# Two residual additions move from GpSimd to VectorE

### Which function is being tuned?

```python
x = x + _layernorm(linear_attention(_layernorm(x)))   # 16 heads of 8, causal, RoPE
x = x + _layernorm(ffn(_layernorm(x)))                # 2 layers, each:
#   x = x + local_attention(qkv(shift_token(x))) @ wo   (8 heads of 64, windows of 64)
#   h = layernorm(shift_token(x)) * lg + lb; a, g = split(h @ w1 + b1)
#   x = x + (a * gelu(g)) @ w2 + b2
```

### Which lines change?

The steps add_mid and add_out leave GpSimd's list and stand in VectorE's list directly behind the norms that they follow (norm_attn and norm_out). Their operands, shapes and types are the same, and the signals that ln_mid and the store wait for are now raised by VectorE. All other steps keep their order.

```diff
 "vector":
-  ... ln_attn:000 den:030 norm_attn:000 arope:011 ln_mid:000 ...
+  ... ln_attn:000 den:030 norm_attn:000 add_mid:000 arope:011 ln_mid:000 ...
-  ... norm_attn:010 ss:000 rope:000 arope:031 qslot:001 ss:010 ln_mid:010 ...
+  ... norm_attn:010 add_mid:010 ss:000 rope:000 arope:031 qslot:001 ss:010 ln_mid:010 ...
-  ... norm_attn:001 phi:031 sh:000 qslot:021 ln_mid:001 ...
+  ... norm_attn:001 add_mid:001 phi:031 sh:000 qslot:021 ln_mid:001 ...
-  ... norm_attn:011 gate:030 gate:040 gate:050 ln_mid:011 ...
+  ... norm_attn:011 add_mid:011 gate:030 gate:040 gate:050 ln_mid:011 ...
-  ... norm_out:000 o:121 w2:110 ln_out:010 norm_ffn:101 o:131 wo:121 norm_out:010 wo:131 ...
+  ... norm_out:000 add_out:000 o:121 w2:110 ln_out:010 norm_ffn:101 o:131 wo:121 norm_out:010 add_out:010 wo:131 ...
-  ... norm_out:001 w2:111 ln_out:011 norm_out:011
+  ... norm_out:001 add_out:001 w2:111 ln_out:011 norm_out:011 add_out:011
 "gpsimd":
-  ... r_attn:000 aq:030 add_mid:000 ar:001 ar:011 slots:030 r_mid:000 ...
+  ... r_attn:000 aq:030 ar:001 ar:011 slots:030 r_mid:000 ...
   (the other seven likewise)
@@ store
-                    sp.wait_ge(*pool_out.at(st))
+                    sp.wait_ge(*dve_out.at(st))
@@ ln_mid
-                    dve.wait_ge(*pool_xmid.at(st))
+                    dve.wait_ge(*dve_xmid.at(st))
@@ vector
+                def add_mid(st, b):
+                    dve.wait_ge(*dve_ln["attn"].at(st))
+                    dve.tensor_tensor(x_in[:, st.n, tiles(st), :], x_in[:, st.n, tiles(st), :],
+                                      att_rows[:, st.n, tiles(st), :], ALU.add).then_inc(dve_xmid.of(st), 1)
+                def add_out(st, b):
+                    dve.wait_ge(*dve_ln["out"].at(st))
+                    dve.tensor_tensor(x_in[:, st.n, tiles(st), :], x_fin[:, st.n, tiles(st), :],
+                                      x_in[:, st.n, tiles(st), :], ALU.add).then_inc(dve_out.of(st), 1)
@@ gpsimd
-                def add_mid(st): ...   (the same on pool)
-                def add_out(st): ...
```

More of the change, by code:

```diff
@@ L150 @@
         ln_in:011 phi:010 arope:020 qslot:000 den:010 phi:020 arope:030 mask:000 qslot:010 norm_in:011 den:020
[L151 to L164, removed]
@@ L165 @@
-        ln_ffn:101 gate:150 max:131 norm_out:000 o:121 w2:110 ln_out:010 norm_ffn:101 o:131 wo:121 norm_out:010 wo:131
-        h2t:101 sh:111 ln_ffn:111 gate:101 gate:111 norm_ffn:111 gate:121 h2t:111 w2:101 ln_out:001 gate:131 gate:141
-        gate:151 norm_out:001 w2:111 ln_out:011 norm_out:011
+        mask:010 phi:030 arope:001 qslot:020 ln_attn:000 den:030 norm_attn:000 add_mid:000 arope:011 ln_mid:000
+        qslot:030 mask:020 phi:001 norm_mid:000 mask:030 phi:011 den:001 arope:021 h:000 ln_attn:010 den:011
@@ new lines @@
+        norm_attn:010 add_mid:010 ss:000 rope:000 arope:031 qslot:001 ss:010 ln_mid:010 mask:001 norm_mid:010 rope:010
+        h:010 max:000 qslot:011 ss:020 rope:020 mask:011 max:010 o:000 ss:030 rope:030 o:010 wo:000 phi:021 max:020
+        ln_attn:001 den:021 wo:010 norm_attn:001 add_mid:001 phi:031 sh:000 qslot:021 ln_mid:001 ln_ffn:000 max:030
+        mask:021 norm_ffn:000 norm_mid:001 o:020 h2t:000 den:031 h:001 o:030 gate:000 gate:010 gate:020 qslot:031
+        ss:001 w2:000 rope:001 h:100 wo:020 mask:031 ss:100 rope:100 wo:030 ss:011 rope:011 rope:110 sh:010 max:100
@@ new lines @@
+        ln_ffn:010 ss:110 norm_ffn:010 max:001 ln_attn:011 o:100 h2t:010 norm_attn:011 add_mid:011 gate:030 gate:040
+        gate:050 ln_mid:011 max:011 w2:010 norm_mid:011 o:001 h:110 max:110 h:011 ss:120 rope:120 ss:021 rope:021
+        o:011 wo:100 rope:130 wo:001 ss:130 o:110 ss:031 wo:011 max:120 sh:001 rope:031 ln_ffn:001 max:021
+        norm_ffn:001 wo:110 h2t:001 sh:100 gate:001 gate:011 gate:021 max:130 w2:001 max:031 h:101 o:021 o:120 ss:101
+        rope:101 o:130 o:031 ss:111 wo:021 ln_ffn:100 rope:111 wo:120 norm_ffn:100 wo:031 max:101 sh:011 h2t:100
@@ new lines @@
+        ln_ffn:011 norm_ffn:011 wo:130 h2t:011 o:101 sh:110 gate:031 gate:041 gate:051 ln_ffn:110 w2:011 gate:100
+        h:111 gate:110 gate:120 norm_ffn:110 ss:121 max:111 rope:121 h2t:110 ss:131 o:111 wo:101 rope:131 gate:130
+        gate:140 max:121 wo:111 w2:100 ln_out:000 sh:101 ln_ffn:101 gate:150 max:131 norm_out:000 add_out:000 o:121
+        w2:110 ln_out:010 norm_ffn:101 o:131 wo:121 norm_out:010 add_out:010 wo:131 h2t:101 sh:111 ln_ffn:111 gate:101
+        gate:111 norm_ffn:111 gate:121 h2t:111 w2:101 ln_out:001 gate:131 gate:141 gate:151 norm_out:001 add_out:001
@@ L168 @@
+        w2:111 ln_out:011 norm_out:011 add_out:011
     """,
@@ L187 @@
         r_in:000 r_in:010 slots:000 ar:000 r_in:001 ar:010 future:000 aq:000 ar:020 r_in:011 aq:010 slots:010
[L188 to L196, removed]
+        tables:000 slots:020 ar:030 aq:020 lower:000 r_attn:000 aq:030 ar:001 ar:011 slots:030 r_mid:000 masks:000
+        aq:001 r_attn:010 slots:001 aq:011 slots:011 norms:000 normalize:000 r_mid:010 norms:010 normalize:010
+        slots:021 tables:100 ar:021 norms:020 normalize:020 ar:031 norms:030 normalize:030 r_attn:001 aq:021 shx:000
+        r_ffn:000 r_mid:001 slots:031 aq:031 lower:100 norms:001 normalize:001 norms:100 normalize:100 shx:010
+        norms:011 normalize:011 r_ffn:010 norms:110 r_attn:011 normalize:110 r_mid:011 norms:120 normalize:120
+        norms:021 normalize:021 norms:130 normalize:130 shx:001 r_ffn:001 norms:031 normalize:031 shx:100 norms:101
+        normalize:101 r_ffn:100 norms:111 shx:011 r_ffn:011 shx:110 normalize:111 r_ffn:110 norms:121 normalize:121
+        norms:131 normalize:131 shx:101 r_ffn:101 r_out:000 r_out:010 shx:111 r_ffn:111 r_out:001 r_out:011
     """,
@@ L404, in build @@
         pool_rstd = {k: signal(f"pool_rstd_{k}", n, SPANS, 2) for k, n in ln_kinds.items()}
-        pool_xmid = signal("pool_xmid", 1, SPANS)
-        pool_out = signal("pool_out", 1, SPANS)
+        dve_xmid = signal("dve_xmid", 1, SPANS)
+        dve_out = signal("dve_out", 1, SPANS)
         pool_ar = signal("pool_ar", 1, NT)
@@ L1246, in _ @@
                         "ln_ffn": (ln_ffn, None), "ln_out": (ln_out, None),
-                        "norm_out": (norm_out, None), "arope": (rope_linear, "aqkv"),
+                        "norm_out": (norm_out, None), "add_mid": (add_mid, None), "add_out": (add_out, None), "arope": (rope_linear, "aqkv"),
                         "phi": (phi_linear, None), "qslot": (slots_linear, "cu"), "den": (denominators, "cu"),
@@ L1277, in rstd @@
                                        ALU.pow).then_inc(pool_rstd[k].of(st), 1)
[L1279 to L1291, removed]
                 def rotate_linear(st):
@@ L1390, in normalize @@
                                                [P, HEADS, DH]), ALU.mult).then_inc(pool_qk.of(st), 1)
-                does = {"aq": divide_linear, "slots": slots_linear, "lower": lower_weights, "tables": turn_tables, "masks": turn_masks, "future": mask_future, "shx": unshifted, "add_mid": add_mid, "add_out": add_out,
+                does = {"aq": divide_linear, "slots": slots_linear, "lower": lower_weights, "tables": turn_tables, "masks": turn_masks, "future": mask_future, "shx": unshifted,
                     "ar": rotate_linear, "norms": norms, "normalize": normalize}
```

### What does the profiler show before the change?

The page is one execution under the profiler, slowest core; times in us unless marked ns, Lnnn a source line. Parts: engine busy times, 40 slices in busy tenths (PEclk is TensorE's granted clock), DMA queues, the critical chain, the costliest instruction groups (busy, mean ns, idle before and its releaser), DMA issues.

```text
span 246.3 us, 6963 instructions; the slowest of 8 cores (244.4 to 246.4 us)
## 1 busy us (share of the span) xinstructions
PE 210.8 (86%) x2454; PEld 154.3 (63%) x2454; DVE 188.3 (76%) x480; ACT 178.4 (72%) x426; POOL 146.9 (60%) x245
## 2 busy tenths in 40 slices
PE   0879689868899999997799999899998988989680
PEld 0345537334579686566685868677895856978570
DVE  1589899999678878998676998576895688766552
ACT  2257644698787798767989857999759499996630
POOL 6456871779967526899570799740561918832322
PEclk9979999999999999999999999999999999999995
DMA  6689200101010100102001112000210000200001
GB/s 122 170 190 303 76 0 3 25 20 24 3 46 23 24 3 22 36 11 68 1 4 43 45 25 65 4 3 1 47 24 0 22 3 3 68 3 21 24 0 43
DMA packets 5553, 9.95 MB, mean 40 GB/s; under 512 B 912, under 2 KB 2192, under 8 KB 5520
## 3 DMA queue, kind: packets, MB, share of 16 engines
q1 hardware_dynamic: 5088, 8.89, 14.2%
q10 hardware_dynamic: 432, 0.62, 1.2%
HBM read 5.26 MB, written 0.52 MB: 23 GB/s over the span
## 4 chain that ended last, share of the span: by engine, by line
PE 52%; DVE 15%; ACT 15%; POOL 8%; issue 7%; DMA 1%; POOLq 0%; ACTq 0%; DVEq 0%
PE psum L736 7%; PE psum L676 7%; ACT probs L928 5%; PE psum L791 5%; PE psum L755 4%; PE psum L719 4%; PE psum L804 4%; PE psum L688 3%; PE psum L707 3%; PE psum L625 3%; PE psum L747 2%; POOL qk_rows L1384 2%; POOL qk_rows L1388 2%; DVE s_low L1181 2%; PE psum L621 1%
## 5 line engine op out<-in xcount | busy, mean ns | idle before, releaser
L1384 POOL TENSOR_TENSOR qk_rows<-qk_rows,qk_tmp 128x512 f32<-128x512 f32 x32 | 40.8, 1274 | 1.4 <-DVE qk_tmp L1170 1.4
L928 ACT ACTIVATE probs<-psum,s_low 128x128 f32<-128x128 f32 x128 | 34.9, 391 | 2.7 <-DVE s_low L1181 2.7
L676 PE MATMUL psum<-wqkv_sb,h_cols 128*128 128x512 f16 x144 | 34.4, 380 | 1.9 <-ACT h_rows L952 0.8
L1388 POOL TENSOR_TENSOR qk_rows<-qk_rows,qk_rnorm 128x512 f32<-128x512 f32 x32 | 33.6, 1050 | 2.5
L676 PEld LDWEIGHTS psum<-wqkv_sb,h_cols 128*128 128x128 f16 x144 | 12.8, 98 | 18.0 <-issue 3.4
L883 ACT ACTIVATE qk_sq<-psum 128x512 f32<-128x512 f32 x32 | 18.3, 610 | 6.8 <-PE psum L676 6.8
L1152 DVE TENSOR_REDUCE qk_sum<-qk_sq 128x16 f32<-128x1024 f32 x16 | 19.4, 1214 | 4.1 <-ACT qk_sq L883 4.1
L1369 POOL TENSOR_TENSOR qk_step<-qk_guess 128x16 f32<-128x16 f32 x16 | 3.5, 216 | 31.6 <-ACT qk_guess L893 31.6
L1167 DVE TENSOR_TENSOR qk_rows<-psum,rope 128x512 f32<-128x512 f32 x32 | 21.9, 684 | 0.0
L1170 DVE TENSOR_TENSOR qk_tmp<-psum,rope 128x512 f32<-128x512 f32 x32 | 21.8, 682 | 0.0
L1181 DVE TENSOR_REDUCE s_low<-psum 128x8 f32<-128x1024 f32 x16 | 19.5, 1217 | 1.7 <-PE psum L707 1.3
(11 more groups left out here) (171 smaller groups left out, 538.2 us busy)
## 6 DMA issues: line engine op xcount, KB each, us to landing
v_even<-v_rows SPq DMA_DIRECT2D x28, 130.0 KB, 2.3
qk_rows<-in_wqkv SPq DMA_DIRECT2D x1, 768.0 KB, 5.4
k_cols<-in_wqkv SPq DMA_DIRECT2D x1, 768.0 KB, 11.8
x_in<-in_x SPq DMA_DIRECT2D x4, 128.0 KB, 5.5
probs<-in_constants SPq DMA_DIRECT2D x1, 512.0 KB, 10.0
wo_sb<-in_wo SPq DMA_DIRECT2D x1, 512.0 KB, 9.8
out<-x_in SPq DMA_DIRECT2D x4, 128.0 KB, 1.7
w_sb<-in_w SPq DMA_DIRECT2D x1, 384.0 KB, 12.8
```

The source lines that it names most:

```text
L676: mm = pe.matmul(to[:, :], h_cols[st.l][:, x_half, st.j * P:(st.j + 1) * P], wqkv_sb[:, st.l, w_half, w * INNER:(w + 1) * INNER], start=(n ...
L928: act.activation(probs[st.l][:, n, :], bank[b[half]][:, c * P:(c + 1) * P], ACT.Exp, bias=s_low[st.l][:, a, n:n + 1]).then_inc(act_p.of(st ...
L1384: pool.tensor_tensor(rows(w), rows(w), qk_tmp[l][:, w, :], ALU.add).then_inc(pool_qk.of(st), 1)
L1388: pool.tensor_tensor(heads64(rows(w)), heads64(rows(w)), qk_rnorm[l][:, a, w * HEADS:(w + 1) * HEADS].unsqueeze(2).to_broadcast([P, HEADS, ...
```

### How fast was the old version?

| | before |
|---|---|
| median of 3 runs | 247.95 us (247.89 to 248.66) |
| the profiled execution, time / span of the profiled core | 248.35 us / 246.3 us |
| TensorE busy | 210.8 us, 86% |
| VectorE busy | 188.3 us, 76% |
| ScalarE busy | 178.4 us, 72% |
| GpSimd busy | 146.9 us, 60% |
| chain that ended last: PE / DVE / ACT / POOL | 52% / 15% / 15% / 8% |

### Faster or slower?

The edit cost 1.0% of the run time.

The changed kernel took 250.56 us against 247.95 us: the ratio is 1.0102, with a 95% interval of 1.0068 to 1.0136. That is slower by 1.0%, and beyond the range of 247.2 to 249.1 us.

A forecast was written before the change was run, and what follows sets the result against it. The prediction took the kernel, where the change acts early, as bound by the order of work on VectorE. Its terms, 0.25 + 0.42 - 0.35 = +0.3 us, gave 248.2 us, between 247.2 and 249.1.

The forecast's parts named there:

- An addition on VectorE: Each of the eight moved additions, with all operands in SBUF, was to take 0.42 us on VectorE when undisturbed.
- The first addition: First x_mid addition: VectorE gives up a 0.18 us wait for GpSimd's sum and spends 0.42 us, about +0.25 us.
- The second: Second x_mid addition: stands on the chain directly ahead of VectorE's reduction of qk_sq, +0.42 us.
- The third: Third x_mid addition: falls where TensorE is nearly full, counted as nothing.
- The fourth: Fourth x_mid addition: falls before a VectorE wait of 2.41 us on ScalarE, counted as nothing.
- GpSimd's free time buys nothing: Claim that time freed on GpSimd gains nothing more, as few of its operations lie on the chain.
- The outputs: Four output additions: the last shortens the tail by 0.30 us plus about 0.05 for the handoff between engines, -0.35 in the sum.
- The other three: Three output additions in slices where VectorE is busy 5 to 7 tenths, counted as nothing.
- The way to a slower kernel that the prediction named: VectorE's additions collide with GpSimd's work, 1.29 instead of 0.42 us: 0.87 us more on the first, about 249.1 us.

### Why was the prediction wrong?

The main cause of the 1.0%: GpSimd lost a wait. Its list had the fourth x_mid addition ahead of the normalizing of q and k, and waiting there for VectorE's norm had kept it idle while VectorE did the subtraction of h_cols. With the addition gone, GpSimd's 1.27 us sum starts just ahead of that subtraction, which takes 1.36 instead of 0.42 us; TensorE's wait for the norm behind it grows from 0.49 to 1.44 us on every core, and on one or two of the eight cores of the two profiled executions its granted clock then falls to 0.50 (1.2 GHz), which costs 1.66 us more. With that wait alone put back, and all eight additions on VectorE, the ratio is 1.0008 instead of 1.0102, the subtraction takes 0.41 us again and no core falls to half clock.

Point by point:

- An addition on VectorE takes 0.42 us. Right for six of the eight (0.42 to 0.43); two met GpSimd's operations and took 0.75 and 0.51 us.
- The first addition costs 0.25 us. Mis-sized: it stretched to 0.75 us against GpSimd's sum of the rotation, and the next statistics came 0.53 us later, the next norm 0.45 us later.
- The second costs 0.42 us. Right: 0.46 us. Of the 0.9 us that the first two cost together, 0.23 to 0.39 us reached the end where only these two were moved, and the ratio there was 1.0014 (0.9995 to 1.0033).
- The third costs nothing, as TensorE is nearly full there. Right in size: the delay is 0.91 us ahead of it and 0.91 us behind it.
- The fourth costs nothing, because VectorE waits behind it. This is the step that failed: with it, every core is 0.95 us later, and those at half clock 2.6 us. The addition itself does stand in idle time. But the step priced only the operation on the engine that receives it, and the prediction held that GpSimd's free time buys nothing. Freed, GpSimd starts its next work about 2.0 us earlier relative to VectorE's subtraction, and with only this addition moved the kernel is already slower by 0.48% (0.34 to 0.63%).
- The outputs: the last saves 0.35 us. Right: on core 5 the delay falls from 1.79 us at the last statistics to 1.45 us at the end. The other three were counted as nothing; 0.18 us of delay came with them, since the first stands ahead of work that TensorE waits for. With only the outputs moved the ratio is 0.9997 (0.9968 to 1.0025).
- The way to a slower kernel that the prediction named was a collision of an addition with GpSimd's work, 0.87 us on the first. That collision came, but cost 0.33 us (0.75 for 0.42 us). The one that decides has the same mechanism and another victim: an operation that the change doesn't touch, with a norm behind it that TensorE waits for. The clock's fall was in neither the sum nor the range.

How this adds up on a core at full clock: 0.9 us from the first two additions and 0.95 us from the collision make 1.85 us at the fourth x_mid; 0.25 us is taken up on the way (at the next subtraction of h_cols the kernel before has the same collision, 1.43 us, and the changed one has not, 0.50 us), the output additions lose 0.18 and win 0.35 us, and 1.45 us is left. A core at half clock ends 3.0 us late, and the slowest core sets the time: in the profiled execution core 2, at 248.4 us, against a slowest core of 246.4 us before. The spans and mean clocks of three cores of the changed kernel:

```profile
core 1: 247.3 us, clock 0.988
core 2: 248.4 us, clock 0.988
core 3: 245.6 us, clock 0.995
```

Cores 1 and 2 are the two at half clock behind TensorE's wait, core 3 is not. The span also holds the different starts, so that core 5, at full clock there, has 247.3 us too, and the mean clock holds other stretches: core 4, at full clock there, has 0.988. What share of the 1.0% is the clock's alone was not separated.

### What carries over to other kernels?

An operation that an engine gives up is also a wait that it gives up: ask what the engine does next, how much earlier, and which operation of another engine then runs beside it. Look for two-operand SBUF operations of VectorE that something waits for, and keep GpSimd's long two-operand work off their time, if need be with a bare wait. Here 0.95 us more of TensorE's wait cost up to 2.7 us on the 8 of 32 cores whose clock fell, measured at the statistics that follow, so price such a wait with the clock in mind.

### What did the runs show of the hardware?

Where GpSimd had started an operation on SBUF first, a VectorE operation with both operands in SBUF did not end before it in these two cases of the changed kernel: it ended 0.27 us behind GpSimd's end for the subtraction of h_cols (122.58 against 122.31 us on core 5), 0.29 us for the first addition (33.51 against 33.22 us on core 2). The norm beside GpSimd's next operation, which reads PSUM and one scalar pair, kept its 0.72 us. The Trainium skill, page "SBUF — State Buffer", section "Who interferes with whom", says that a VectorE instruction with two SBUF inputs contends with a GpSimd instruction that reads SBUF, and that issue order decides who blocks. The traces agree on both: VectorE's subtraction lost 0.94 us when GpSimd's sum was 0.18 us ahead, and GpSimd's sum lost 0.24 us when VectorE's addition was 0.05 us ahead. At the next subtraction, in the kernel before, GpSimd was 0.13 us ahead and VectorE took 1.43 us; with only the fourth addition moved VectorE was 0.14 us ahead and took 0.47 us, and GpSimd took 1.45 for 1.27 us.

TensorE's granted clock fell to 0.50 around its wait of 1.4 to 1.5 us in 8 of 32 cores of the four profiled executions that have the late subtraction (the changed kernel twice, only the fourth addition moved, the kernel before with three extra subtractions ahead), and in none of the 32 cores of the four without it (the kernel before, the changed kernel with GpSimd's wait put back, only the first two additions moved, only the output additions moved; there TensorE waits about 0.5 us). On core 2 of the changed kernel TensorE had been busy 1.09 of the 2 us from 120 to 122 us, and its wait ran to 122.9 us. All cores of a kernel had the same wait to within 0.02 us; which of them fell differed from execution to execution and is not explained by these runs.
